# Scaling h by its inverse root mean square on ScalarE instead of VectorE

## The edit

`hn_norm` moves from VectorE's list to ScalarE's. It waits for the same two semaphores and writes the same tile, as an activation Copy with a per-partition scale. On ScalarE it stands behind `h_square` and ahead of `s0_exps_first`; in the list of the last passes it stands behind `xn_move` and ahead of `conv_silu`. On VectorE it stood behind `s0_shift_first`, and in the last passes first of all.

```diff
@@ -642,6 +642,11 @@
                 act.wait_ge(h_ready, t + 1)
                 act.activation(junk[:, 0:D], h[:, t % FULL, :], ACT.Square, accum_out=st[:, 4:5]).then_inc(h_sq, 1)
 
+            def hn_norm(t):
+                act.wait_ge(h_rms, t + 1)
+                act.wait_ge(hn_turned, t)
+                act.activation(hn, h[:, t % FULL, :], ACT.Copy, scale=st[:, 5:6]).then_inc(hn_ready, 1)
+
             def s0_exps_first(t):
                 exps(G0[0], 0, sc0[:, t % 2, :], s0_sub, t + 1)
 
@@ -736,7 +741,7 @@
             act.wait_ge(ld_small, 32)
             act.activation(a_neg, a_neg, ACT.Exp).then_inc(aneg_exp, 1)
 
-            steps = [(conv_silu, 3), (late_move_first, 0), (h_square, 2), (s0_exps_first, 0), (hn_move, 2), (late_move_second, 0), (s0_exps_rest, 0),
+            steps = [(conv_silu, 3), (late_move_first, 0), (h_square, 2), (hn_norm, 2), (s0_exps_first, 0), (hn_move, 2), (late_move_second, 0), (s0_exps_rest, 0),
                      (p0_move, 1), (conv_in_bc, 2), (dt_exps, 2), (u_move, 4), (conv_in_x, 2), (u_square, 4), (gate_tanh, 2),
                      (p0_move_last, 1), (mask, -1), (x_move, 3), (decay, 3), (b_move, 3), (x_weigh, 3), (y0_square, 1), (x2_square, 4),
                      (seg_exps, 3)]
@@ -751,7 +756,7 @@
             s0_exps_rest(1)
             run_steps(SECOND, [s for s in steps[early:] if s[0] not in (s0_exps_rest, p0_move)], whole_only, carried_only)
             run_steps(REST, steps, whole_only, carried_only)
-            last_steps = [(h_square, 2), (xn_move, 5), (conv_silu, 3), (hn_move, 2), (u_square, 4), (conv_in_bc, 2), (dt_exps, 2), (conv_in_x, 2),
+            last_steps = [(h_square, 2), (xn_move, 5), (hn_norm, 2), (conv_silu, 3), (hn_move, 2), (u_square, 4), (conv_in_bc, 2), (dt_exps, 2), (conv_in_x, 2),
                           (gate_tanh, 2), (u_move, 4), (s1_exps, 5), (x_move, 3), (decay, 3), (b_move, 3),
                           (x2_square, 4), (seg_exps, 3), (p1_move, 5)]
             run_steps(LAST, last_steps, whole_only, carried_only)
@@ -846,11 +851,6 @@
                     s = seg[:, t % 2, g * 512:(g + 1) * 512].rearrange("p (h k) -> p h k", k=P)
                     dve.tensor_tensor(s, ps[6 + g][:, :].rearrange("p (h k) -> p h k", k=P), gm[:, t - PRE, :].unsqueeze(1).to_broadcast([P, HM // 2, P]),
                                       ALU.mult).then_inc(mix_ready[g], 1)
-
-            def hn_norm(t):
-                dve.wait_ge(h_rms, t + 1)
-                dve.wait_ge(hn_turned, t)
-                dve.tensor_scalar(hn, h[:, t % FULL, :], st[:, 5:6], None, ALU.mult).then_inc(hn_ready, 1)
 
             def s0_shift(gs, t):
                 shifted(G0, gs, sc0[:, t % 2, :], mx0, s0_ready, s0_max, s0_sub, p0_turned, t + 1, max(t - 1, 0))
@@ -1022,7 +1022,7 @@
             dve.wait_ge(aneg_exp, 1)
             dve.tensor_scalar(a_neg, a_neg, -1.0, -1e30, ALU.mult, ALU.max).then_inc(prep, 1)
 
-            steps = [(from_state, 4), (conv_out, 3), (s0_shift_first, 0), (hn_norm, 2), (gate, 4), (s0_shift_rest, 0),
+            steps = [(from_state, 4), (conv_out, 3), (s0_shift_first, 0), (gate, 4), (s0_shift_rest, 0),
                      (next_state, 4), (bound_state, 3), (dt_in, 2), (s0_sums, 0), (dt_poly, 2), (conv_bc, 2), (dt_sum, 2), (s0_norm, 0), (dt_decay, 2), (conv_x_first, 2),
                      (gate_in, 2), (conv_x_rest, 2), (y0_add, 1), (y0_scale, 1), (causal, 3), (x2_add, 4), (y0_norm, 1), (mix, 3),
                      (xn_norm, 4)]
@@ -1052,7 +1052,7 @@
             run_steps(SECOND, [s for s in steps if s[0] not in (s0_shift_first, s0_shift_rest)], whole_only, {next_state})
 
             run_steps(REST, steps, whole_only, {next_state})
-            last_steps = [(hn_norm, 2), (from_state, 4), (conv_out, 3), (next_state, 4), (gate, 4), (dt_in, 2),
+            last_steps = [(from_state, 4), (conv_out, 3), (next_state, 4), (gate, 4), (dt_in, 2),
                           (dt_poly, 2), (conv_bc, 2), (dt_sum, 2), (dt_decay, 2), (conv_x_first, 2), (gate_in, 2), (s1_shift, 5), (s1_sums, 5), (causal, 3),
                           (x2_add, 4), (s1_norm, 5), (mix, 3), (xn_norm, 4), (conv_x_rest, 2), (out_add, 5)]
             run_steps(LAST, last_steps, whole_only, {next_state})
```

## What the kernel has to compute

```python
def _rms(x, w):
    return x * jax.lax.rsqrt(jnp.mean(x * x, axis=-1, keepdims=True) + EPS) * w

# first layer, end: x = query + out
...
h = gamma * (x - mu) * jax.lax.rsqrt(var + LN_EPS) + beta
# Mamba-2 block, start
zxbcdt = _rms(h, norm_w) @ in_proj_w
z, xBC, dt = ...
conv = conv_b + sum((padded[:, k:k + L, :] * conv_w[:, k] for k in range(D_CONV)))
xBC = jax.nn.silu(conv)
...
h1 = h + _rms(y * silu(z), gnorm_w) @ out_proj_w
return cross_attention(h1, ctx)
```

## The kernel as it stood

| | before |
|---|---|
| time, median of 2 runs | 244.1 us (243.93 to 244.28) |
| the profiled execution's own time | 244.34 us |
| span of its slowest core | 242.6 us (all cores 240.7 to 242.6) |
| granted TensorE clock | 0.999 to 1.0 of full speed |
| TensorE busy | 225.7 us (93%) |
| VectorE busy | 182.5 us (75%) |
| ScalarE busy | 119.2 us (49%) |
| GpSimd busy | 64.7 us (27%) |
| chain that ended last | TensorE 61%, VectorE 22%, issue 7%, ScalarE 7%, GpSimd 2% |

### One profiled run, no edit

One profiled execution on the slowest core, in us unless ns is written; L12 is line 12 of the kernel. 1 busy time (PEld: TensorE's weight loads), 2 busy tenths in 40 slices (PEclk: granted clock), 3 DMA queues, 4 the chain that ended last, 5 costly groups with the idle time before them and its releaser, 6 DMA issues.

```text
span 242.6 us, 3803 instructions; the slowest of 8 cores (240.7 to 242.6 us)
## 1 busy us (share of the span) xinstructions
PE 225.7 (93%) x1197; PEld 173.2 (71%) x1197; DVE 182.5 (75%) x438; ACT 119.2 (49%) x335; POOL 64.7 (27%) x133
## 2 busy tenths in 40 slices
PE   7998999998979989999979979999997999999994
PEld 6985986767649659678667657677875768777773
DVE  6368785776978699699699599898766899855460
ACT  0065321438258557656666557538435762544311
POOL 9400530121021240240240170480273063211100
PEclk9999999999999999999999999999999999999999
DMA  5999500101020010020010000000000000000000
GB/s 128 318 355 325 177 1 3 45 3 44 0 49 0 0 45 4 0 45 3 1 45 0 24 1 0 22 3 0 0 3 1 1 0 24 0 1 20 3 22 22
DMA packets 5762, 10.54 MB, mean 43 GB/s; under 512 B 1520, under 2 KB 4208, under 8 KB 5232
## 3 DMA queue, kind: packets, MB, share of 16 engines
q1 hardware_dynamic: 5456, 10.27, 13.7%
q10 hardware_dynamic: 288, 0.05, 0.1%
HBM read 9.79 MB, written 0.52 MB: 43 GB/s over the span
## 4 chain that ended last, share of the span: by engine, by line
PE 61%; DVE 22%; issue 7%; ACT 7%; POOL 2%; POOLq 0%; DVEq 0%; ACTq 0%
PE ps L1155 14%; PE ps L1138 7%; PE ps L1176 6%; DVE xbc L931 5%; PE ps L1082 4%; PE ps L1103 3%; PE ps L1358 3%; PE ps L1327 3%; PE ps L1299 3%; PE ps L1197 2%; PE ps L1148 2%; ACT dbxt L618 2%; DVE mx L768 2%; PE ps L1285 1%; PE ps L1319 1%
## 5 line engine op out<-in xcount | busy, mean ns | idle before, releaser
L1155 PE MATMUL ps<-vo,pT 128*128 128x256 f32 (+1 forms) x200 | 46.8, 381 | 1.0 <-ACT pT L565 1.0
L1155 PEld LDWEIGHTS ps<-vo,pT 128*128 128x128 f32 (+1 forms) x200 | 36.7, 190 | 8.2 <-issue 4.0
L931 DVE SCALAR_TENSOR_TENSOR xbc<-raw,cols,xbc 128x128 f32<-128x128 f32 x132 | 39.6, 363 | 0.8 <-ACT xbc L668 0.4
L1138 PE MATMUL ps<-qk,xT 128*128 128x462 f32 (+1 forms) x96 | 37.1, 508 | 0.6 <-DVE qk L976 0.6
L1138 PEld LDWEIGHTS ps<-qk,xT 128*128 128x128 f32 x96 | 18.1, 190 | 13.6 <-issue 11.0
L559 ACT ACTIVATE sc<-sc 128x462 f32<-128x462 f32 (+1 forms) x32 | 16.4, 528 | 22.1 <-DVE sc L774 21.7
L1176 PEld LDWEIGHTS ps<-hnT,w_in 128*128 128x128 f32 x180 | 21.3, 191 | 7.6 <-issue 4.6
L1176 PE MATMUL ps<-hnT,w_in 128*128 128x128 f32 x180 | 23.7, 280 | 3.0 <-ACT qk L701 2.0
L456 POOL TENSOR_SCALAR st<-st 128x1 f32<-128x1 f32 x24 | 4.9, 204 | 60.3 <-ACT junk_u L654 24.4
L774 DVE TENSOR_TENSOR sc<-ps,mx 128x462 f32<-128x462 f32 (+1 forms) x32 | 17.9, 559 | 2.3
L768 DVE TENSOR_REDUCE mx<-ps 128x6 f32<-128x462 f32 (+1 forms) x32 | 17.6, 551 | 2.2 <-PE ps L1142 1.3
(11 more groups left out here) (169 smaller groups left out, 437.4 us busy)
## 6 DMA issues: line engine op xcount, KB each, us to landing
w_in<-in_in_proj SPq DMA_DIRECT2D x1, 1288.0 KB, 18.8
wk<-in_Wk SPq DMA_DIRECT2D x4, 256.0 KB, 6.3
wqT<-in_WqT SPq DMA_DIRECT2D x2, 512.0 KB, 9.1
xT<-in_xT SPq DMA_DIRECT2D x8, 128.0 KB, 2.1
wv<-in_Wv SPq DMA_DIRECT2D x1, 1024.0 KB, 10.8
wo<-in_Wo SPq DMA_DIRECT2D x1, 1024.0 KB, 14.0
wl<-in_l SPq DMA_DIRECT2D x1, 1024.0 KB, 16.3
xb<-in_x SPq DMA_DIRECT2D x8, 128.0 KB, 2.9
```

Source lines behind the costliest of these rows:

```text
L931: dve.scalar_tensor_tensor(x, raw[:, j, k - 1:k - 1 + P], cw[:, j, k - 1:k], x, ALU.mult, ALU.add).then_inc(done, 1)
L1138: pe.matmul(ps[g][:, 0:w], xT[:, k, :], qk0[:, k, h0 * SK:h0 * SK + w], start=(k == 0), stop=False)
L1155: m = pe.matmul(acc, pT[0:rows, k, :], vo[0:rows, k * D:(k + 1) * D], start=(k == 0), stop=(k == len(kts) - 1))
```

## Expected

It took a short chain through hn to hold TensorE back in each pass, with VectorE close to full. 1.8 + 0.5 - 0.3 = 2.0 us off 244.1 gave 242.1 us, range 240.8 to 243.9.

## On the chip

The kernel now needs 1.1% less time.

The changed kernel takes 241.88 us (median of 11 runs) where the kernel before, run beside it, takes 244.71: a ratio of 0.9893 with a 95% interval of 0.9858 to 0.9928, about 1.1% or 2.6 us faster. The forecast was 242.1.

What follows compares the result with a forecast made beforehand.

Steps and rivals of the forecast that it cites:

- hnT gains 0.46 us: Four middle passes: hn scaled on ScalarE before the exponential lets hnT's move start 0.46 us sooner, 1.8 us in all.
- VectorE's 0.5 us: VectorE, close to full in the same passes, gives back about 0.5 us, added to the 1.8 us.
- the first tile nothing, the second 0.2, the seventh 0.3: Passes where VectorE's scaling took down to 0.34 us: gains of nothing, 0.2 and 0.3 us in first, second and seventh.
- ScalarE takes 0.42 us and delays nothing: ScalarE, idle between square and exponential, scales h in 0.42 us, ending near 122.65, before the exponential can start at 122.79.
- the eighth tile costs 0.3 us: Eighth pass: hn about 1.1 us later behind the move of xn, next tanh pushed some 0.4 us; 0.3 us charged.
- The rival: VectorE's taps set each pass, time given back is lost, eighth pass pays 1.1 us: 245.0 us; no separate chance given.

## Afterwards

### Why the prediction was right, and where it was not

The time is right: 242.1 us forecast, 241.88 measured, well inside the range of 240.8 to 243.9. Several of the steps to it are not, and part of the closeness is luck. Two measures are used below: an interval runs from the last layer-norm instruction of one tile to that of the next, and the tail from that of the eighth tile to the end.

**The main cause.** VectorE sets the pace of the passes, and the change takes its scaling of h out of the place where it costs most. A copy of the changed kernel in which ScalarE gives hn just as early, but VectorE still does its old scaling into a scratch tile in the old place, took 245.38 us where before takes 245.44: all of the gain is gone. In the third to sixth interval the profile lists no idle time of VectorE but one wait for the layer norm's power (2.3 to 2.5 us, 0.8 in the sixth); the 0.55 us that are taken from its stretch of maxima and subtractions come out of the interval nearly whole (0.42 to 0.56). A further 1.03 us come from the seventh interval, where the shorter queue changes which of VectorE and GpSimd holds the other off.

**Step: "hnT gains 0.46 us", four times, makes 1.8.** The prediction held that an earlier hn lets the move of hnT, and with it TensorE, start 0.46 us sooner in each of the third to sixth interval. The price was near (the four intervals shortened by 0.42, 0.56, 0.55 and 0.49 us, 2.0 in all), but its reason was wrong. With hnT alone early the first of the four gained 0.11 and the others nothing: VectorE was as late as before, and TensorE's projection of dt waited for its last subtraction, which frees the PSUM bank (0.36 us in the fifth interval). I named VectorE's 0.5 us and put it beside the sum, when it was the sum. An earlier hn has the other part: it must keep up. With VectorE relieved, but hn made on ScalarE behind the first exponential, VectorE waited 0.40 and 0.57 us for TensorE in the fifth interval and the kernel took 249.0 us, 1.2% more than before; most of that went with clock cuts, as the one core without a cut had a span of 242.0 us. VectorE relieved with hn just as late as before was not run. The rows of before allow an estimate: the projection of dt, which did not wait for VectorE there, ended 5.88 us behind h, and VectorE, relieved, would come for it at 5.36, so it would lose about 0.5 of its 0.55 us again in the fifth interval. By that estimate both parts were needed there.

**Step: the first tile nothing, the second 0.2, the seventh 0.3.** The first was so within its scatter, the second gave 0.26. The seventh was mis-sized: it gave 1.03 us. With the seventh tile's scaling alone put back on VectorE the interval was 20.29 us again instead of 19.26. VectorE's product with the gate stood 0.09 us behind GpSimd's product for the segment sums and was held for 2.37 us; 0.34 us of work less ahead of it puts it 0.08 us in front, and it takes 0.69. The trace of before already had the 2.37 us, beside the 0.69 of the same instruction a tile later. The Trainium skill, "SBUF — State Buffer", section "SBUF: two separate sides", describes such an exclusive lock on the ports that VectorE and GpSimd share, given to "whichever ... starts first", also for a VectorE operation with two inputs in SBUF against a GpSimd operation that reads SBUF. The traces agree in both orders, with the numbers above.

**Step: ScalarE takes 0.42 us and delays nothing.** It took 0.51 us with a float32 result; the 0.42 was that of the square, whose result is bfloat16 and not float32 like the tiles around it. The exponential still began on time, 2.57 us behind h against 2.58 before. The move of hnT came 0.56 us sooner, not 0.46: it began 0.09 us ahead of the listed end of the exponential, which the prediction had taken for its earliest start.

**Step: the eighth tile costs 0.3 us.** The prediction had hn about 1.1 us late behind the move of xn, ScalarE's next tanh pushed by 0.4, and 0.3 left of it at the end. Right in mechanism and near in size: hn ends 1.16 us later behind h than before, the tanh starts 0.40 us later (5.91 against 5.51), and the tail is 0.22 us longer at full clock. With that tile's scaling alone back on VectorE the tail was 65.45 us against 65.66. Not foreseen was that TensorE's wait there, 1.29 us, is followed by a lower clock on half of the cores, and tails of 66.4 us.

**The sum.** Intervals and tail give 3.3 - 0.2 = 3.1 us at full clock, where 2.0 were forecast; the median moved by 2.6 to 2.8 us. The profiled slowest core had its clock cut, and others did not; how much of the difference that explains was not isolated. The two misses, the seventh interval left too small and the clock cuts left out, pull against each other, and this helped the total to come out close. So did the starting point: the forecast took 2.0 us from 244.1, while the kernel before, run beside the changed one, took 244.71.

**The rival.** The way to the other side was that VectorE sets each pass and so the time given back is lost. For the third to sixth interval its premise was true and its conclusion false: the change shortens VectorE's queue itself. Its eighth pass paid 0.22 us at full clock and not 1.1. Its price of 245.0 us does not add up either: no gain and 1.1 us more than 244.1 is 245.2.

### What to carry to other kernels

Before a gain is booked on a result that comes sooner, ask what else its reader waits for: here VectorE came for the result of TensorE's projection of dt 0.04 us after it was there, so shortening VectorE's queue pays only if hn comes sooner too, and an hn that comes sooner alone paid nothing. Doubling the work on the engine that was relieved, with its result thrown away, tests the second in one run. An engine whose only idle time in a whole pass is one wait for its own chain is the pace, even if it is busy 75% of the time and another 93%. Where two engines' instructions start within a tenth of a microsecond of each other and hold each other off, a small shift decides which of them pays, and that can be worth more than the work that was moved.

### What the runs showed of the hardware

- In the kernel before, VectorE's scaling of 128x256 float32 took 0.34 us alone, 0.64 when it started while GpSimd's update of the state ran (it ended 0.16 us behind that update), and 1.12 when it started 0.07 us after the update did. In the changed kernel ScalarE's scaling took 0.50 to 0.51 us, in the third to sixth interval beside the same GpSimd instruction.
- VectorE's product of two 128x512 operands in SBUF took 0.69 us alone and 2.37 us behind a GpSimd product of 1.9 us; GpSimd's took 2.37 when it came second.
- A granted clock near half of full speed followed TensorE waits of 1.3 to 1.9 us for hn, on some cores and not on others at the same place in the program; the kernel before had such a wait of 1.37 us in its sixth interval and no cut. A cut cost about 0.8 us in the tail, and about 1.6 us in the sixth interval of the kernel that scales behind the exponential. What decides between the cores stays open.
